# A mixture-of-experts stage laid out in two phases: 14 full tiles ahead of the last pair's routing, 18 behind it

### What does this kernel compute?

```python
x = x + tanh(g_xattn[1]) * L1_xattn(layernorm(x), ctx)       # 16 heads, z-normalized output
# L1_ffn on layernorm(x):
logits = xr @ routing_weights
top_vals, top_idx = top_k(softmax(logits), 2)
hmid = gelu(einsum('th,ehd->etd', xr, W1) + b1)              # 256 -> 512
y = einsum('etd,edo->eto', hmid, W2) + b2                    # 512 -> 256
out = einsum('te,eto->to', gates, y)
x = x + tanh(g_ffn[1]) * out
```

### What does the change do?

EARLY is 14: of the 28 batches' worth of 100 entries that seven pairs give, at least 14 tiles are full whatever the routing. These are laid out from the counts of the first seven pairs, as soon as VectorE has copied the last attention outputs. The remaining 18 tiles are laid out after the last pair has been ranked. The routing of the last pair moves from ahead of the tiles to between them: each engine's part of it is called at a given tile. The 14 early tiles get row buffers of their own and one of the two transpose banks goes, the softmax of the two best logits moves to the end, and the weight loads wait in another order. The loops of ScalarE and VectorE are unrolled.

```diff
+EARLY = (2 * (B - 2) * S - E * (P - 1) + P - 1) // P
...
+    def number_last(self, pool, j, again):
+        pool.wait_ge(self.rowed.sem, self.rowed.at(j, 2))
+        self.number(pool, j, 0, self.rows)
+        self.number(pool, j, 1, again)
+
+    def scatter_last(self, pool, rows_in, again, k):
+        self.store(pool, rows_in, again if k else self.rows, k)
...
-                if sched is final:
-                    router.z_scales(pool, i)
-                    router.scales(pool, i)
-                    router.note(pool, i)
-                    rank_and_store(i, sched, 0)
...
+                    if sched is final and p == STEPS + LAG_VALUE - 1:
+                        last_experts["lay_early"](dve)
+                if sched is final:
+                    average_z(end, end, final)
...
-    def lay_tiles(dve):
+    def lay_tiles(dve, early):
+        here = slice(0, EARLY) if early else slice(EARLY, TILES)
...
-        own.link(dve, v.tensor_scalar(need_i[r, :], T["run"][r, 0, 0, :], float(P - 1), None, ALU.add))
+        own.link(dve, v.tensor_scalar(need_i[r, :], T["run"][r, 0, 0, :], 0.0 if early else float(P - 1), None, ALU.add))
...
     def sync(sp, before_last_rows):
...
         sp.wait_ge(tiles_ready, 1)
-        firsts = [find_first(t) for t in range(ROOMS)]
-        sp.wait_ge(T["dispatched"][1], 16 * 2 * B)
-        for m in range(ROOMS):
-            load_rows(firsts[m], m)
...
+        sp.wait_ge(T["dispatched"][1], 64 * (PAIRS - 1))
+        for t in range(6):
+            load_rows(t)
+        before_last_rows()
+        for t in range(6, EARLY):
+            load_rows(t)
+        sp.wait_ge(tiles_ready, 2)
+        sp.wait_ge(T["dispatched"][1], 64 * PAIRS)
+        wait(sp, x_turned, *at_tile(ROOMS - 1))
+        sp.wait_ge(aimed, ROOMS)
+        for t in range(EARLY, TILES):
+            load_rows(t)
...
     def gpsimd(pool, z_scales, scales, route, number, scatter):
...
-        take_aim(0)
-        take_aim(1)
-        for t in range(TILES):
-            if t + 2 < TILES:
+        z_scales()
+        pool.wait_ge(tiles_ready, 1)
+        for t in range(6):
+            take_aim(t)
+        send_back(0)
+        scales()
+        for t in range(6, EARLY):
+            take_aim(t)
+        send_back(1)
+        send_back(2)
+        number()
+        send_back(3)
+        send_back(4)
+        route()
+        scatter(0)
+        send_back(5)
+        scatter(1)
+        for t in range(6, TILES):
+            if EARLY <= t + 2 < TILES:
                 take_aim(t + 2)
             send_back(t)
...
     def tensor(pe, route):
...
         for t in range(TILES):
+            if t == EARLY - 1:
+                pe.wait_ge(tiles_ready, 2)
             up(*divmod(t, 2))
+            if t == GRADED:                     # GRADED is 6
+                route("G")
+            if t == GRADED + 1:
+                route("C")
             if t + 1 < TILES:
                 find_owner(t + 1)
-                turn(*divmod(t + 1, 2))
+                turn(t + 1)
+            if t == 1:
+                pe.wait_ge(w_in, T["w_late_value"])
             if t:
                 down(*divmod(t - 1, 2))
+            if t == GRADED - 1:
+                route("N")
...
+    def scalar(act, z_rows, make_rows):
+        for t in range(TILES):
+            if t + 1 < TILES:
+                keep_rows(*divmod(t + 1, 2))
+            gelu(*divmod(t, 2))
+            if t + 2 < TILES:
+                stage(t + 2)
+            if t == 0:
+                z_rows()
+            if t == 2:
+                make_rows()
+        exps(act)
...
+    def vector(dve, add_z, route):
+        for t in range(TILES):
+            add_b1(*divmod(t, 2))
+            if t == GRADED:
+                route("G")
+            if t == GRADED + 1:
+                route("C")
+            if t:
+                add_b2(*divmod(t - 1, 2))
+            if t == 1:
+                add_z()
+            if t == GRADED - 1:
+                route("N")
+            if t == LAID:                       # LAID is 9
+                counted(dve, PAIRS - 1)
+                lay_tiles(dve, False)
+        v.tensor_tensor(ex[r, :, :], top[r, :, :], top[r, :, 0:1].to_broadcast((S, B, E)), ALU.subtract).then_inc(diff_ready, 1)
+        add_b2(*divmod(TILES - 1, 2))
+        weigh(dve)
         combine(dve)
```

More of the change, by code:

```diff
@@ L335, in number, with store, scatter @@
                                                               ALU.add))
[L337 to L342, removed]
+    def store(self, pool, rows_in, rows, k):
+        for s in range(2):
+            pool.indirect_dma_start(out=rows_in[:, :], in_=rows[0:S, s * self.wide:(s + 1) * self.wide], in_offset=None,
+                                    out_offset=bass.IndirectOffsetOnAxis(ap=self.scat[0:S, k, s:s + 1], axis=0)
+                                    ).then_inc(self.dispatched, 16)
+    def scatter(self, pool, rows_in, j):
         for k in range(2):
-            rows = again if k and again is not None else self.rows
-            if k and self.n and again is None:
+            if k and self.n:
                 pool.wait_ge(self.dispatched, 64 * j + 32)
-            if again is None and self.wide > D and (self.n or k == 0):
+            if self.n or k == 0:
                 self.number(pool, j, k, self.rows)
[L349 to L352, removed]
+            self.store(pool, rows_in, self.rows, k)
+    def number_last(self, pool, j, again):
[4 more added lines that the diff above has]
+        self.store(pool, rows_in, again if k else self.rows, k)
 class Layer:
@@ L534, in units_of, with slots_in_step, last_unit, counted @@
         return sched.slots[p]
-    def counted(eng):
-        eng.wait_ge(router.routed.sem, router.routed.at(PAIRS - 1, 1))
+    end = PAIRS - 1
+    def slots_in_step(sched):
+        return range(STEPS + LAG_VALUE + 1 if sched is final else STEPS)
+    def last_unit(kind):
+        u = final.units.index((kind, 0, 0, 0))
+        return u, final.units[u]
+    def counted(eng, j):
+        eng.wait_ge(router.routed.sem, router.routed.at(j, 1))
     passing.close()
@@ L598, in rank_and_store @@
                 router.route(pool, i + part)
-                router.scatter(pool, D_["xs1"], i + part, None if part else rows_again)
+                if part:
+                    router.scatter(pool, D_["xs1"], i + part)
             router.credit_pool(pool)
@@ L625, in _ @@
                 steps(i, full if i < PAIRS - 1 else final)
-            last_experts["gpsimd"](pool)
+            last_experts["gpsimd"](pool, z_scales=lambda: router.z_scales(pool, end), scales=lambda: router.scales(pool, end),
+                                   route=lambda: (router.note(pool, end), rank_and_store(end, final, 0)),
+                                   number=lambda: router.number_last(pool, end, rows_again),
+                                   scatter=lambda k: router.scatter_last(pool, D_["xs1"], rows_again, k))
         @block.tensor
@@ L759, in steps @@
                 first_one = isinstance(i, int) and i == 0
-                for p in range(len(sched.slots)):
+                for p in slots_in_step(sched):
                     behind = lagging(p, LAG_VALUE, i)
@@ L802, in _ @@
             iterations(pe, steps)
-            last_experts["tensor"](pe)
+            last_experts["tensor"](pe, lambda kind: project(*last_unit(kind), final, end))
         def take_values(eng, copy, me, u, unit, sched, i):
@@ L872, in steps @@
                     if j is not None:
-                        router.make_rows(act, j, rows_again if p >= STEPS else None)
+                        router.make_rows(act, j)
             router.credit_scalar(act)
@@ L906, in _ @@
             iterations(act, steps)
-            last_experts["scalar"](act)
+            last_experts["scalar"](act, z_rows=lambda: router.z_rows(act, end), make_rows=lambda: router.make_rows(act, end, rows_again))
         @block.vector
@@ L1000, in norm, with average_z, add_z @@
                                         ALU.mult).then_inc(normed.sem, 1)
+            def average_z(i, j, sched):
+                w = sched.units.index(("W", 1, 0, j - i if isinstance(i, int) else -1))
+                dve.wait_ge(taken["D"].sem, taken["D"].at(i, sched.owner[w][1]))
+                router.own.begin(j)
+                router.moments(dve, router.z_averaged)
+            def add_z():
+                router.add_z(dve, end)
+                router.moments(dve, router.averaged)
             def keep_group(j, v):
@@ L1024, in steps @@
                     if j is not None:
[L1025 to L1028, removed]
+                        average_z(i, j, sched)
                     j = pair_at(i, p, Z_AT + 1)
@@ L1070, in _ @@
             iterations(dve, steps)
-            last_experts["vector"](dve)
+            last_experts["vector"](dve, add_z, lambda kind: take(*last_unit(kind), final, end))
         @block.sync
@@ L1104, in _, with before_last_rows @@
```

(202 more changed lines are left out.)

5 lines of the change are left out of this document (2 added, 3 removed).

### What did one profiled run look like?

One profiled execution on the slowest core, in us unless ns is written; L12 is line 12 of the kernel. 1 busy time (PEld: TensorE's weight loads), 2 busy tenths in 40 slices (PEclk: granted clock), 3 DMA queues, 4 the chain that ended last, 5 costly groups with the idle time before them and its releaser, 6 DMA issues.

```text
span 1443.3 us, 35737 instructions
## 1 busy us (share of the span) xinstructions
PE 1275.1 (88%) x10592; PEld 1029.4 (71%) x10592; DVE 863.9 (60%) x2869; ACT 841.3 (58%) x2243; POOL 447.3 (31%) x825
## 2 busy tenths in 40 slices
PE   5898899898089999889999999999999999739992
PEld 3666666666078888778787777878787887539991
DVE  4766676676236465785676767666676767423323
ACT  3888777787046555575564646555564656325552
POOL 5336555554313324410023121121213121222321
PEclk9999999999589999999999999999999999859996
DMA  7943223220236342500000000000000011412225
GB/s 210 367 167 115 95 76 115 104 71 16 61 121 205 125 166 98 130 13 13 13 13 24 11 12 12 11 23 12 23 11 24 0 41 71 177 34 68 69 64 151
DMA packets 45834, 113.01 MB, mean 78 GB/s; under 512 B 9176, under 2 KB 29336, under 8 KB 42172
## 3 DMA queue, kind: packets, MB, share of 16 engines
q1 hardware_dynamic: 38080, 95.18, 20.3%
q0 software_dynamic: 7168, 14.99, 3.3%
q10 hardware_dynamic: 480, 1.64, 0.4%
HBM read 68.34 MB, written 47.65 MB: 80 GB/s over the span
## 4 chain that ended last, share of the span: by engine, by line
PE 62%; DVE 4%; DMA 2%; issue 2%; ACT 2%; POOL 1%; ACTq 0%; DVEq 0%; SPq 0%; POOLq 0%
PE b_ps_p L668 8%; PE b_ps_p L662 8%; PE f_ps L2206 6%; PE b_ps_t L730 6%; PE f_ps L2191 6%; PE b_ps_s L718 5%; PE b_ps_s L752 5%; PE f_ps L2570 4%; PE b_ps_p L689 4%; PE f_ps L2579 4%; PE b_ps_p L657 3%; DMA w<-by_token 1%; ACT b_prob L838 1%; PE f_ps L2181 1%; PE f_ps L2555 1%
## 5 line engine op out<-in xcount | busy, mean ns | idle before, releaser
L846 ACT COPY b_prob_t<-b_ps_t 128x300 f32<-128x300 f32 x256 | 103.8, 406 | 150.4 <-PE b_ps_t L730 148.8
L838 ACT ACTIVATE b_prob<-b_prob,b_low 100x361 f32<-100x361 f32 x256 | 153.4, 600 | 19.7 <-DVE b_low L986 19.1
L1594 ACT ACTIVATE a_prob<-a_prob,a_low 100x361 f32<-100x361 f32 x256 | 153.4, 601 | 0.2 <-DVE a_low L1737 0.2
L662 PE MATMUL b_ps_p<-b_context_part,b_wk_part 128*128 128x362 f32 x768 | 150.0, 338 | 0.4 <-DVE b_keys_lo L917 0.4
L668 PE MATMUL b_ps_p<-b_wv_part,b_context_part 128*128 128x512 f32 (+1 forms) x576 | 149.7, 404 | 0.0
L986 DVE CUSTOM_DVE_ANT_0 b_prob<-b_ps_s,b_mask_bias 100x361 f32<-100x361 f32 x256 | 124.7, 531 | 38.7 <-PE b_ps_s L718 21.6
L1737 DVE CUSTOM_DVE_ANT_0 a_prob<-a_ps_s,a_mask_bias 100x361 f32<-100x361 f32 x256 | 121.4, 531 | 31.3 <-PE a_ps_s L1486 28.6
L1602 ACT COPY a_prob_t<-a_ps_t 128x300 f32<-128x300 f32 x256 | 97.5, 407 | 63.1 <-PE a_ps_t L1496 61.9
L730 PE MATMUL b_ps_t<-ident,b_prob 100*128 100x100 f32 x768 | 118.2, 263 | 13.0 <-ACT b_prob_t L846 9.9
L662 PEld LDWEIGHTS b_ps_p<-b_context_part,b_wk_part 128*128 128x128 f32 x768 | 125.3, 189 | 1.3 <-DVE b_keys_lo L917 0.7
L730 PEld LDWEIGHTS b_ps_t<-ident,b_prob 100*128 100x128 f32 x768 | 78.0, 141 | 59.5 <-issue 39.7
(11 more groups left out here) (306 smaller groups left out, 2650.2 us busy)
## 6 DMA issues: line engine op xcount, KB each, us to landing
rows_in<-zero SPq DMA_DIRECT2D x44, 514.0 KB, 6.1
w<-in_c_fc SPq DMA_DIRECT2D x8, 1024.0 KB, 7.6
w<-in_c_proj SPq DMA_DIRECT2D x8, 1024.0 KB, 6.3
a_context<-in_ctx SPq DMA_DIRECT2D x16, 361.0 KB, 3.6
b_context<-in_ctx SPq DMA_DIRECT2D x16, 361.0 KB
rows_in<-rows_in SPq DMA_DIRECT2D x8, 514.0 KB, 5.3
f_xe<-rows_in SPq DMA_DIRECT2D x8, 514.0 KB, 3.6
f_xe<-rows_in SPq DMA_DIRECT2D x32, 128.5 KB, 2.1
```

What stands on the lines that cost most here:

```text
L662: ins = nc.tensor.matmul(bank[:, 0:LN2], w_parts["k"][a][:, k, t * P:(t + 1) * P], cx_parts[s][b][:, k, :], start=m == 0, stop=m == DK * l ...
L838: nc.scalar.activation(prob[0:S, k, 0:L], prob[0:S, k, 0:L], ACT.Exp, bias=low[0:S, k:k + 1], scale=-1.0, accum_out=total[0:S, k:k + 1]).t ...
L1594: nc.scalar.activation(prob[0:S, k, 0:L], prob[0:S, k, 0:L], ACT.Exp, bias=low[0:S, k:k + 1], scale=-1.0, accum_out=total[0:S, h:h + 1]).t ...
```

### How long did it take before?

| what | value |
| --- | --- |
| median of 3 runs | 1445.42 us (1442.4 to 1445.94) |
| the profiled execution's own time | 1445.03 us |
| its span in the profile | 1443.3 us |
| mean granted TensorE clock | 0.955 |
| busy share: PE, PEld, DVE, ACT, POOL | 88%, 71%, 60%, 58%, 31% |

### Did it help?

The kernel now needs 1.7% less time.

| | before | after |
| --- | --- | --- |
| median | 1445.03 us (4 runs) | 1419.88 us (4 runs) |
| ratio | | 0.9829, 95% interval 0.9812 to 0.9846 |
| span of the profiled execution | 1443.3 us | 1417.8 us |
| mean granted TensorE clock | 0.955 | 0.967 |

A forecast was written before the change was run, and what follows sets the result against it. Latency bound where the change acts, with TensorE the bound from 1300 to 1412.4; 30 us earlier start of tile 0, less 2 for routing products and 3 for layout and GpSimd, off 1445.4, gives 1420 us, range 1413 to 1431.

The forecast's parts named there:

- Tile 0 starts 30 us earlier: Ahead of the tiles: tile 0's first W1 product 3 to 4 us behind the last projection, near 1260.5, 30 us earlier.
- The tiles take about 5 us longer: Between tiles: routing products cost TensorE about 2 us, VectorE's second layout and GpSimd's diversion another 2 to 3 us.
- A cold start of TensorE remains either way: At tile 0: TensorE still starts cold, its W1 product having taken 3.75 us at half clock; no saving counted.
- The rows of the last pair are there in time: Before tile 14, needed near 1316: last pair ranked around tile 7, near 1292, its rows there by 1308.
- GpSimd falls behind by some 10 us and the four buffers cover it: During the tiles: GpSimd lags some 10 us, catches up 0.6 us a tile, and four output buffers cover the lag.
- The tail is unchanged: After the last tile: no change in time, as the softmax hides behind the read-back.
- The strongest counter-case: Before tile 14: GpSimd's late ranking and scatters stall TensorE over 30 us, about 1452 us; chance of slower 0.03.

### Why the prediction came out at the measured time, and which of its steps missed

The main cause, shown: the normalization, routing and scatters of the last pair stood between attention and the first expert tile, and are now done while the 14 early tiles are computed. With everything else of the change kept and only that chain put back ahead of tile 0, the kernel took 1444.26 us, ratio 0.9996 (0.9983 to 1.0009) to the kernel before: the whole gain of 1.7% went with it. The prediction named this cause and forecast 1420 us; 1419.88 were measured. Two of its terms were off by 2.7 and 3.4 us, though, and these offset each other, so that the sum came out this close is luck in part.

- *Tile 0 starts 30 us earlier: too much.* It started at 1263.1 and not at 1290.3, 27.3 us earlier. The last projection ended 0.9 us later than in the profile of before: VectorE's last copies of attention outputs came 2.6 us later (1253.63 and not 1251.03), and the projection took 3.67 us (granted clock 1.00) in place of 5.38 (0.68), which is luck. Of the 2.6 us some 2 go with the change: from the first copy of an attention output to the first of the last pair it takes 564.7 to 565.0 us in three profiles of programs with the change and 562.5 to 562.9 us in three without it. The forecast put this at nothing, and what in the change costs it stays open. Between the projection and tile 0's first W1 product 3 to 4 us were forecast, for loading, transposing and copying; 5.2 were measured. The forecast named loading, transposing and copying and left out what comes ahead of the load. VectorE starts the early layout only when it has copied the last attention output, and needs 3.9 us, to 1257.9, the very moment at which the projection ends; the last scatter of the earlier pairs landed then too (issued at 1255.1, 2.8 us to landing), so these rows were there in time, as forecast, but with nothing to spare. SyncE then reads the table and issues for 2.1 us, as tile 0 waits for the second of two row loads, issued at 1260.0, which lands after 2.0 us. With tile 0 waiting for its own load alone, its product came 4.0 us behind the end of the layout instead of 5.2, but tile 1 then stood until the other loads of its group had landed, and in a single run the time did not fall. These loads of 128.5 KB, issued by SyncE, took 2.0 to 2.1 us. The Trainium skill, "DMA: Bandwidth & Descriptors", section "Anatomy of one DMA — SWDGE (gpsimd) path", gives a transfer issued by GpSimd a fixed cost of about 2 us, to which the time of the bytes is added; the trace agrees, with 2.4 us for each of GpSimd's last two sends of 128 KB.
- *The tiles take about 5 us longer, for the routing's products, the second layout and GpSimd's other work: the parts were about right, the sum was not.* They took 124.1 us after 122.5, 1.6 us more. The routing's products lie on TensorE's path with 0.34, 0.63, 0.13 and 0.22 us, 1.3 us together where 2 were forecast. For VectorE's second layout and GpSimd's diversion 2 to 3 us were forecast: the layout cost TensorE 1.15 us, GpSimd nothing, and a wait that the forecast didn't have 0.8 us, when ScalarE normalized the last pair's rows between two tiles (four operations, 2.2 us). In the kernel before with TensorE kept at full clock ahead of tile 0, the tiles took 118.5 us. Of the 5.6 us above that, tile 0's slow first product is 1.3 us (3.36 and not 2.02), so all that was put between the tiles cost some 4.3 us, shorter waits included, where 5 were forecast. The rest of the miss is 2.7 us of cold start that the next step didn't expect to be saved.
- *A cold start of TensorE remains either way: it remained, but smaller, so this step missed.* In the profile before, the first two W1 products ran at half clock, 3.75 us each (granted clock 0.50); in the profile after the first took 3.36 (0.58) and the second 2.02 (1.00). With TensorE kept at full clock ahead of tile 0 in the kernel before, the tiles took 118.5 us in place of 122.5: the cold start had cost 4.0 us there and cost 1.3 us after the change. It isn't shown that the short gap saved it. With the change kept but the routing ahead of tile 0, and so with a gap of 31.8 us, the second product ran at full clock as well. The clock differs between profiles of identical work: the last projection took 5.38 us in the profile of before, and 3.68 in two profiles whose program is the same up to there.
- *The rows of the last pair are there in time: held.* The routing chain ran some 20 us longer than before, as its steps wait their turn between sends and tiles, and still ended well ahead of need. The last scatter landed at 1307.3, where 1308 was forecast. Tile 14's rows were asked for at 1309.4, behind the second layout, and with 2.1 us of landing were there at 1311.5; the transposes ran at 1318.1, 6.6 us later, where 1316 was forecast.
- *GpSimd falls behind by some 10 us and the four buffers cover it: held.* Tile 5's result was ready at 1293.3 and was sent at 1301.9, 8.6 us later; the next sends followed at 3.1 to 3.9 us each, and in the trace no VectorE addition waited for a send to free its buffer.
- *The tail is unchanged: held*, 30.6 after 30.4 us, although the softmax of the two best logits now stands there.

The strongest counter-case, in which the last pair's rows come so late that TensorE stands before tile 14, didn't arise, for the 6.6 us above. Another explanation, that much of the gain is the clock staying up ahead of the tiles, is answered by the kernel before with TensorE kept busy until just ahead of tile 0: 1440.75 us against 1443.22, ratio 0.998 (0.9962 to 0.9998). That bounds what a warm start of the tiles is worth at 0.4%, against 1.7%.

Sum by the profiles, in us: 27.3 from the start of tile 0, less 1.6 of longer tiles, less 0.2 in the tail, which is 25.5; the spans differ by 25.5.

Open: how far the clock's moment of rise, which differs between the profiles, depends on the change, and why the second attention takes some 2 us longer with it.

### What carries over to other kernels?

Where a latency chain of one last item holds back a stage, ask which part of the stage doesn't depend on it whatever the data are: here counting alone proves that 14 tiles are full before the last pair is known. Such a chain may grow, here by 20 us, as long as its end stays ahead of its first consumer, so compute that one margin and not the cost of each step. When a chain is taken away, look for what stands next in line (here the layout and, just as late, the earlier pairs' last scatter, then the table reads and the second load): it sets the new start, and is easily left out of the sum.

### What did the runs show of the hardware that was not expected?

- The clock's rise after the same kind of gap isn't the same from profile to profile. After the routing chain, TensorE ran both first tiles' W1 products at half clock in the kernel before (3.75 us twice, granted clock 0.50), and only the first in the changed kernel with the routing put back (3.75 at 0.50, then 2.02 at 1.00). These are two kernels with one profile each. The Trainium skill, "TensorE: Matmul & The Clock Gate", section "What's actually happening", says that the number of slow products of one kernel varies from run to run; the last projection's 5.38 us in the kernel before, and 3.68 us in two profiles with the same program up to there, agree.
- A gap of 2.5 us between two tiles was followed by a slow product: with tile 0 at full clock (2.02 us) and TensorE then waiting for rows, tile 1's product took 3.21 us (granted clock 0.59).
- A 128x256 f32 product with its own weights shows as two matmuls in the trace. The 40 products that were added ahead of tile 0 in the kernel before show as 80 and took 19.1 us, 0.48 us a product, part of it at half clock, so a fill has to be sized by these pairs.
